# Four transposed attention tiles made in one slot instead of one per slot, in an adaLN block kernel

### What does this kernel compute?

```python
h = _layernorm(x) * (1 + ca) + sa
Xn = _layernorm(h, gamma, beta)
Q, K, V = split(Xn @ W_in + b_in, 3)
K, V = _rotary(K), _rotary(V)
A = sum(_cos_sim(K) * _cos_sim(V), axis=-2)
A = 0.5 * A + 0.5
x = x + ga * ((A[:, None, :] * Q) @ W_out + b_out + h)
h = _layernorm(x) * (1 + cb) + sb
x = x + gb * (fwht(silu(h @ W1.T) * (h @ W3.T)) @ W2.T)
```

### What does the change do?

All four transposes go to slot 4: tiles 0 and 1 ahead of `down`, tiles 2 and 3 behind it, two tiles in each bank. VectorE and ScalarE take all four in slot 4 too; `norm_h` of tile 3 moves from slot 5 to slot 4.

```diff
-BANK0 = ["z1T0", "z1T1", "K0", "z1T2", "K1", "z1T3", "K2", "K3", "A", "Q1", "O0", "O2", "h2T0", "h2T2"]
-BANK1 = ["V0", "V1", "V2", "V3", "Q0", "Q2", "Q3", "O1", "O3", "h2T1", "h2T3"]
-
-PIECE_A = {4: ["z1T0"], 5: ["z1T1", "V0"], 6: ["z1T2", "V1"], 7: ["z1T3", "V2"], 8: ["V3"], 9: ["Q0"],
+BANK0 = ["z1T0", "z1T2", "K0", "K1", "K2", "K3", "A", "Q1", "O0", "O2", "h2T0", "h2T2"]
+BANK1 = ["z1T1", "z1T3", "V0", "V1", "V2", "V3", "Q0", "Q2", "Q3", "O1", "O3", "h2T1", "h2T3"]
+
+PIECE_A = {4: ["z1T0", "z1T1"], 5: ["V0"], 6: ["V1"], 7: ["V2"], 8: ["V3"], 9: ["Q0"],
            10: ["Q2"], 11: ["Q3"], 12: ["O1"], 13: ["O3"], 14: ["h2T1"], 15: ["h2T3"]}
-PIECE_B = {5: ["K0"], 6: ["K1"], 7: ["K2"], 8: ["K3"], 10: ["Q1"], 11: ["O0"], 12: ["O2"],
+PIECE_B = {4: ["z1T2", "z1T3"], 5: ["K0"], 6: ["K1"], 7: ["K2"], 8: ["K3"], 10: ["Q1"], 11: ["O0"], 12: ["O2"],
            13: ["h2T0"], 14: ["h2T2"]}
...
@@ VectorE @@
             def attend(j, b, w2_steps=()):
 
-                if 4 <= j < 4 + T:
-                    z1_lo(b, j - 4)
+                if j == 4:
+                    z1_lo(b, 0)
+                    z1_lo(b, 1)
...
                 if j == 4:
                     norm_h(b, 2)
-                if j == 5:
                     norm_h(b, 3)
+                    z1_lo(b, 2)
+                    z1_lo(b, 3)
...
@@ ScalarE @@
             def attend(j, b):
-                if 4 <= j < 4 + T:
-                    t = j - 4
-                    full(act, f"z1T{t}", b)
-                    act.activation(z1t[:, 0, :, tile(t)], bank_of(f"z1T{t}")[:].rearrange("p (c k) -> p c k", k=P), ACT.Copy)\
-                       .then_inc(z1_hi, 1)
+                if j == 4:
+                    for t in range(T):
+                        full(act, f"z1T{t}", b)
+                        act.activation(z1t[:, 0, :, tile(t)], bank_of(f"z1T{t}")[:].rearrange("p (c k) -> p c k", k=P), ACT.Copy)\
+                           .then_inc(z1_hi, 1)
```

### What did one profiled run look like?

How to read it: one execution, slowest core, us unless ns; L and a number is a source line. 1 busy time by engine, 2 the same in 40 slices (tenths; PEclk the granted TensorE clock), 3 DMA queues, 4 the chain that set the end, 5 groups by cost and what they waited for, 6 DMA issues and landing times.

```text
span 3166.3 us, 40494 instructions
## 1 busy us (share of the span) xinstructions
PE 2868.6 (91%) x13268; PEld 1333.6 (42%) x13268; DVE 1836.1 (58%) x4596; ACT 631.3 (20%) x1142; POOL 883.5 (28%) x854
## 2 busy tenths in 40 slices
PE   6367899999989999998999999899999989999999
PEld 2233444444444444444444444444444444444444
DVE  5967547464655746465574746557474655747431
ACT  5331212111121112111121111112111111211111
POOL 1543314132231413223141312314131321413111
PEclk9678999999999999999999999999999999999999
DMA  7100000010101001010100101010010101001000
GB/s 272 53 14 24 1 31 11 1 41 1 41 1 41 1 1 41 1 41 1 41 1 1 41 1 41 1 41 1 1 41 1 41 1 41 1 1 41 1 17 14
DMA packets 39631, 78.14 MB, mean 25 GB/s; under 512 B 4368, under 2 KB 5648, under 8 KB 38880
## 3 DMA queue, kind: packets, MB, share of 16 engines
q1 hardware_dynamic: 39392, 75.02, 6.8%
HBM read 58.10 MB, written 16.91 MB: 24 GB/s over the span
## 4 chain that ended last, share of the span: by engine, by line
PE 33%; issue 26%; DVE 21%; POOL 8%; DMA 4%; ACT 2%; DVEq 1%; POOLq 0%; SPq 0%; ACTq 0%
PE bank L407 3%; PE bank L408 3%; PE bank L409 3%; DMA xa<-in_L_attn_X 3%; PE gate_ps L407 3%; PE acc L428 2%; PE gate_ps L408 2%; PE gate_ps L409 2%; PE lin_ps L409 2%; PE lin_ps L407 2%; PE lin_ps L408 2%; PE acc L429 2%; PE acc L430 2%; DVE hid L889 2%; DVE rs_t L683 2%
## 5 line engine op out<-in xcount | busy, mean ns | idle before, releaser
L1132 POOL TENSOR_TENSOR hl<-hid,hl 128x512 f16<-128x512 f32 x256 | 312.0, 1219 | 1579.1 <-ACT hl L1020 1472.8
L889 DVE SCALAR_TENSOR_TENSOR hid<-lin_ps,u,hid 128x512 f32<-128x512 f32 x256 | 191.4, 748 | 381.3 <-PE lin_ps L409 360.6
L407 PE MATMUL gate_ps<-h2t,w 128*128 128x512 f16 x1024 | 388.9, 380 | 17.8 <-issue 13.0
L407 PE MATMUL lin_ps<-h2t,w 128*128 128x512 f16 x1024 | 388.3, 379 | 17.4 <-DVE hid L889 17.4
L409 PE MATMUL gate_ps<-h2t,w 128*128 128x512 f16 x1024 | 388.8, 380 | 7.7 <-issue 7.7
L428 PE MATMUL acc<-w2t,hl 128*128 128x512 f16 x1024 | 389.3, 380 | 0.2 <-POOL hl L1132 0.2
L408 PE MATMUL gate_ps<-h2t,w 128*128 128x512 f16 x1024 | 388.7, 380 | 0.0
L429 PE MATMUL acc<-w2t,hl 128*128 128x512 f16 x1024 | 388.6, 379 | 0.0
L430 PE MATMUL acc<-w2t,hl 128*128 128x512 f16 x1024 | 388.2, 379 | 0.0
L409 PE MATMUL lin_ps<-h2t,w 128*128 128x512 f16 x1024 | 388.1, 379 | 0.0
L408 PE MATMUL lin_ps<-h2t,w 128*128 128x512 f16 x1024 | 388.1, 379 | 0.0
(11 more groups left out here) (224 smaller groups left out, 4218.0 us busy)
## 6 DMA issues: line engine op xcount, KB each, us to landing
xa<-in_L_attn_X SPq DMA_DIRECT2D x16, 1024.0 KB, 5.3
block_out<-xb SPq DMA_DIRECT2D x64, 256.0 KB, 2.4
w2t<-in_L_ffn_W SPq DMA_DIRECT2D x8, 1024.0 KB, 7.1
w<-in_L_wmod SPq DMA_DIRECT2D x6, 1024.0 KB, 13.6
ca<-mod_rows SPq DMA_DIRECT2D x16, 256.0 KB, 5.6
sa<-mod_rows SPq DMA_DIRECT2D x16, 256.0 KB, 5.7
ga<-mod_rows SPq DMA_DIRECT2D x16, 256.0 KB, 5.9
gb<-mod_rows SPq DMA_DIRECT2D x16, 256.0 KB, 4.2
```

The source lines that it names most:

```text
L407: pe.matmul(ps, lh, rh, start=k == 0, stop=False)
L889: dve.scalar_tensor_tensor(hid[:], lin_ps[:], u3[:, j:j + 1], hid[:], ALU.mult, ALU.mult).then_inc(hid_done, 1)
L1132: pool.tensor_tensor(hl[:, j % 2, 1], hid[:], hl[:, j % 2, 0], ALU.subtract).then_inc(lo_done, 1)
```

### What were the times without the change?

| | before |
|---|---|
| time, median of 3 runs (lowest to highest) | 3167.4 us (3164.27 to 3169.16) |
| span of the profiled execution (no other time of it is on record) | 3166.3 us |
| TensorE matmul (PE) busy | 2868.6 us, 91% |
| VectorE (DVE) busy | 1836.1 us, 58% |
| GpSimd (POOL) busy | 883.5 us, 28% |
| ScalarE (ACT) busy | 631.3 us, 20% |

### What was predicted before the run?

TensorE was taken to set the pace in the loop over images. Net 7.8 - 4.5 = 3.3 us per image, 50 us in 15 images, plus 15 us for clock, less 5 us: 3167 + 60 = 3227 us, range 3192 to 3258.

### Faster or slower?

Run time went up by 2.0%.

The changed kernel takes 3226.45 us (median of 4 runs, 3223.62 to 3230.56) against 3165.84 us for the kernel before (median of 4): a ratio of 1.0197, 95% interval 1.0182 to 1.0212. It is slower by 61 us.

The account below looks back on a forecast made before the run.

Parts of the forecast that it names:

- The change takes away 4.5 us of waits per image: TensorE in slots 5 to 7: K products' waits for splits, 3.3 us per image, and lin's for hid, 1.2 us, go.
- A new wait of 7.8 us per image in slot 4: TensorE ahead of z1T2 and z1T3: VectorE is late with splits 0, 1 and norm_h 2, then norm_h 3, 0.9 us more.
- 1 us per image for a lower clock: Matmuls after the new wait begin at 0.61 us instead of 0.38: 1 us per image added, 15 us in all.
- 5 us back in the preparation: Ahead of the loop, where K products wait 17.2 and 9.2 us for splits: 5 us taken back.
- The other way out that was named: VectorE reaches slot 4 early, TensorE hardly waits; 4.5 us won 15 times, some preparation time too: about 3095 us; faster 0.07.

### Why was the prediction right, and which of its terms were not?

3227 us were forecast, and 3226 us came. The main cause is the one named: TensorE works through its program in order, and the change put two transposes (of row tiles 2 and 3, z1T2 and z1T3) in slot 4, whose input VectorE makes late. TensorE stood 6.6 us per image ahead of them, 98.7 us over 15 images, with the gate product of slot 5 ready behind them. With these two transposes moved behind that gate and lin product, and nothing else but the first V product (V0) moved, the kernel took 3126.8 us, 100 us less than the changed kernel. With VectorE's order changed too (the inputs of tiles 2 and 3 ahead of the splits), so that the transposes didn't wait at all, it took 3107.3 us, 119 us less. On queues the Trainium skill ("PSUM — Partial Sum Buffer", section "Engine vs sequencer instructions") says that matmuls start and complete in program order; the trace agrees, with 7.10 us of idle TensorE in one image while later matmuls had all their operands.

Point by point:

- *The change takes away 4.5 us of waits per image.* It did. The 76.6 us of K products waiting for splits (50.2 of them in the loop) and the 17.4 us of lin products waiting for hid have no row in the trace after. In the 3107.3 us kernel, where hardly anything took their place (7.4 us of waits for hid in all are left), an image is 183.7 - 179.2 = 4.5 us shorter than before the change.
- *A new wait of 7.8 us per image in slot 4.* The chain was right: hid of slot 4, the splits of tiles 0 and 1, `norm_h` of tile 2. Its size was high: 6.6 us on average. The wait ahead of z1T2 was forecast at 6.9 us and was 6.3 us on average (5.1 to 7.1), mainly since `norm_h` of tile 2, taken at 1.4 to 1.6 us, took 1.0 us. The first 2.1 us of the wait, on average, pass before VectorE starts hid of slot 4, while it is still at slot 3's layer norm statistics; the 4.2 us behind that are the same in every image. The wait ahead of z1T3 was 0.3 us, not 0.9, since z1T2's own transposes ran at the lower clock, 1.12 us long, and covered more of the second `norm_h`.
- *1 us per image for a lower clock.* This was low. Gate matmuls were busy 398.5, 397.4 and 395.7 us (L407, L408, L409) against 388.9, 388.7 and 388.8 us before: 25.2 us of longer durations. At 0.25 us for each slow one (0.63 against 0.38 us) that is about 100 matmuls, which start 0.43 us apart and not 0.22: about 1.4 us per image. z1T3's transposes add about 0.5 us: from their start to the first gate matmul it is 0.91 us, against 0.43 us at full clock (half of the 0.87 us that the eight in a row ahead of `down` take). So about 1.9 us per image. What the clock costs alone was read from rows; no run isolated it. The Trainium skill ("TensorE: Matmul & The Clock Gate", section "Loop structure matters more than you think") says that long waits between matmuls (for a DMA in its example) let the array go cold and the next ones run at the low clock. The trace agrees, with a granted clock of 0.50 to 0.53 after the wait (0.50 is the 1.2 GHz level), 1.00 in the 7.9 us of matmuls ahead of it, and 1.00 again 4.8 us after its end.
- *5 us back in the preparation.* This step failed. The two long waits there, 9.2 and 17.2 us for splits, went, but 15.3 us ahead of z1T2 stand where 11.4 us ahead of z1T1 stood, the waits for VectorE's split of the feed-forward weights (w13) went from 7.2 to 27.2 us, and the first silu of the loop came 0.4 us later than before. VectorE was the busiest engine of that stretch: 108.7 of the 122 us from 60 to 182 us before the change, 109.7 after, and it took the last K product there at 182.80 and 182.86 us. Its work was only put in another order.
- *Not forecast:* outside slots 3 to 9 an image got 0.7 us shorter. About 0.5 us of it is the Q products, whose matmuls (L407 to L409) were busy 325.0 us against 334.0 us: by the same reckoning some 36 fewer of them ran at the lower clock. The first of them was 0.61 us long in 13 of 15 images before, and in 5 after; why is not shown.

With the measured sizes slots 3 to 9 should lose 6.6 + 1.9 - 4.5 = 4.0 us per image; they lost 4.3, and the 0.3 us between are not accounted for. That the total came out within 1 us is luck: over 15 images the new wait was some 18 us smaller than forecast, the lower clock cost some 14 us more, the 5 us of the preparation were not won, and some 10 us were won elsewhere.

The other way out that was named, VectorE early enough that the gain of 4.5 us is kept, at about 3095 us, is what the 3107.3 us kernel comes near. There VectorE is early and TensorE reaches the transposes later; with VectorE's new order alone the kernel took 3196.4 us, still slower than before the change.

### What carries over to other kernels?

Moving work ahead of its consumers takes their waits away, but the engine that runs it in order must not reach it before its inputs are there. Find when the inputs are ready, on the engine that makes them, and put the work just behind that time, with independent work of the moving engine ahead of it: here 5.2 us of gate and lin products ahead of two transposes, and VectorE's slot in another order, made the same early tiles 60 us faster than the kernel before, where they had been 61 us slower. On the engine that makes the inputs, put first what the other engine waits for.

### What did the runs show of the hardware that was not expected?

The same idle time doesn't always end at the same clock. In the changed kernel the first Q product (Q0) waits 4.5 to 5.0 us for VectorE in each of the 15 images, and its first matmul is 0.39 us long in seven of them, 0.61 us in five and between the two in three. The length of the wait doesn't tell which. Of the two images below the granted clock was 1.00 over the first matmul in the one and 0.50 over it in the other; the matmuls from the third on ran at 0.50 in both:

```profile
584.74 0.39 PE L407 MATMUL bank<-z1t,win 128*128 128x512 f16 x1 [5.01 <-DVE vt L792]
...
1711.46 0.61 PE L407 MATMUL bank<-z1t,win 128*128 128x512 f16 x1 [4.84 <-DVE vt L792]
```

`norm_h`, a VectorE operation with one large operand in SBUF, took at most 0.55 us everywhere in the 3107.3 us kernel, and 0.87 us on average in the changed kernel, where two of its four calls in an image ran beside GpSimd's residual (in the loop 1.01 and 1.49 us on average). Its groups in the changed kernel and in that one:

```profile
L723 DVE TENSOR_SCALAR hbuf<-prod,mv_h,r_h 128x512 f32<-128x512 f32 x64 | 53.3, 874 | 0.6
```

```profile
L723 DVE TENSOR_SCALAR hbuf<-prod,mv_h,r_h 128x512 f32<-128x512 f32 x64 | 32.0, 542 | 0.6
```

The Trainium skill ("SBUF — State Buffer", section "Who interferes with whom") says that VectorE and GpSimd share one pair of ports under an exclusive lock. The longer rows agree with it, 2.42 us for two beside GpSimd's residual and 1.00 us for two ahead of it; which operations take the lock wasn't tried.
